# A fused two-layer metaformer: the first normalisation moved from token-major ScalarE work to channel-major GpSimd work

**Trace summary.** How to read it: one execution, slowest core, us unless ns; L and a number is a source line. 1 busy time by engine, 2 the same in 40 slices (tenths; PEclk the granted TensorE clock), 3 DMA queues, 4 the chain that set the end, 5 groups by cost and what they waited for, 6 DMA issues and landing times. The chain is left out here.

```text
span 5219.6 us, 76282 instructions
## 1 busy us (share of the span) xinstructions
PE 4365.1 (84%) x15697; PEld 2414.3 (46%) x15697; DVE 4103.1 (79%) x12864; ACT 1535.9 (29%) x3499; POOL 2079.6 (40%) x2514
## 2 busy tenths in 40 slices
PE   8999999999999999999969838776776776744777
PEld 4444444444444444444434326555555555522333
DVE  8999999999999999999968638777787787851444
ACT  2222222222222222222227624343343343420000
POOL 3333333333333333333310028667777677730000
PEclk9999999999999999999989869888898888867666
DMA  2333333333333333333369987676676776749899
GB/s 75 111 107 94 109 91 109 100 102 109 91 111 93 107 107 94 110 93 107 95 216 376 399 301 240 226 233 204 224 243 204 229 236 200 239 168 360 359 413 369
DMA packets 497466, 973.14 MB, mean 186 GB/s; under 512 B 111216, under 2 KB 113712, under 8 KB 484848
## 3 DMA queue, kind: packets, MB, share of 16 engines
q1 hardware_dynamic: 492528, 960.58, 55.3%
q0 software_dynamic: 4608, 9.58, 0.7%
HBM read 530.62 MB, written 439.35 MB: 186 GB/s over the span
## 5 line engine op out<-in xcount | busy, mean ns | idle before, releaser
L545 PE MATMUL psum<-basis,herm 128*128 128x512 f32 x4608 | 2147.2, 593 | 0.0
L545 PEld LDWEIGHTS psum<-basis,herm 128*128 128x128 f32 x4608 | 819.7, 191 | 738.1 <-issue 671.8
L701 DVE SCALAR_TENSOR_TENSOR basis<-z,basis 128x512 f32<-128x512 f32 x1792 | 1127.4, 675 | 0.0
L596 ACT ACTIVATE z<-psum 128x512 f32<-128x512 f32 x256 | 152.9, 597 | 1936.6 <-PE psum L531 1936.6
L624 POOL TENSOR_TENSOR rstd<-var_eps,minus_half 128x4 f32<-128x4 f32 x512 | 680.4, 1329 | 40.1
L1058 PE MATMUL psum<-band,blur_in 128*128 128x320 f32 (+4 forms) x2944 | 675.6, 384 | 0.0
L622 POOL TENSOR_TENSOR var_eps<-moments,eps_t 128x4 f32<-128x4 f32 x256 | 141.3, 552 | 1338.7 <-DVE moments L679 926.0
L1058 PEld LDWEIGHTS psum<-band,blur_in 128*128 128x128 f32 x2944 | 551.7, 213 | 116.5 <-issue 24.9
L1099 ACT ACTIVATE blur_in<-psum,shift_c,root 128x128 f32<-128x128 f32 x1024 | 385.3, 459 | 583.8 <-POOL shift_c L1148 578.1
L1039 PE MATMUL psum<-ident,x_ring 128*128 128x128 f32 x1024 | 207.8, 332 | 347.8 <-ACT tokens L1105 347.2
L674 DVE BATCH_NORM_STATS2 sub_stats<-psum 128x6 f32<-128x128 f32 x2048 | 451.3, 281 | 2.9 <-PE psum L562 1.7
(11 more groups left out here) (138 smaller groups left out, 5165.8 us busy)
## 6 DMA issues: line engine op xcount, KB each, us to landing
chunk<-wx_dram SPq DMA_DIRECT2D x40, 2048.0 KB, 19.7
token_dram<-tokens SPq DMA_DIRECT2D x256, 260.0 KB, 4.6
x_in<-in_x_dram SPq DMA_DIRECT2D x256, 256.0 KB, 3.0
x_dram<-x SPq DMA_DIRECT2D x256, 256.0 KB, 2.0
rstd_rows<-rstd_dram SPq DMA_DIRECT2D x256, 256.0 KB, 3.4
wx_dram<-wx SPq DMA_DIRECT2D x32, 2048.0 KB, 6.6
y_dram<-chunk SPq DMA_DIRECT2D x32, 2048.0 KB, 18.8
x_ring<-x_dram SPq DMA_DIRECT2D x256, 256.0 KB, 4.1
```

The costliest lines, as they stand in the source:

```text
L545: mm = pe.matmul(p_conv[c % 2][:], herm[:, k, :], basis[:, c % 2, k, :], start=(k == 0), stop=(k == DEG))
L701: dve.scalar_tensor_tensor(basis[:, k, d, :], z2[:, k, :], float(CENTRE[d]), basis[:, k, d - 2, :], ALU.subtract, ALU.mult).then_inc(basis ...
```

**Timings so far.**

| what | value |
|---|---|
| median of 3 runs | 5217.56 us (5215.13 to 5225.1) |
| profiled execution's own time | 5221.48 us |
| its span in the profile | 5219.6 us |
| mean granted TensorE clock | 0.908 |
| busy, whole span: PE, DVE, ACT, POOL | 84%, 79%, 29%, 40% |
| busy in 1500 to 2000 us (phase A): PE, DVE, ACT, POOL | 487.46, 457.19, 126.26, 183.54 of 500 us |
| granted clock, DMA share in that stretch | 1.00, 0.36 |

**Computes.**

```python
def _ln_c(v, eps=1e-6):                       # norm over the 128 channels
    m = jnp.mean(v, axis=1, keepdims=True)
    s = jnp.var(v, axis=1, keepdims=True)
    return (v - m) / jnp.sqrt(s + eps)

def _L0_conv_ref(x, weights):
    xf = x.reshape(B, C, H * W).transpose(0, 2, 1).reshape(-1, C)
    xf = jnp.tanh(xf) * (np.sqrt(2 * degree + 1) + EPS)
    hermite = _hermite_basis(xf, degree)      # 9 functions: exp(-x^2/2) times polynomials
    y = jnp.einsum('bid,iod->bo', hermite, weights)
    ...

x = x + _L0_conv_ref(_ln_c(x), L0_conv_weights)
t = _to_tokens(x)
t = t + _L0_ffn_ref(_ln_t(t), L0_ffn_W, L0_ffn_V, ...)   # Wx over all tokens, batch norm, a recurrence
...
```

**Change tried.** The root and the shift of the first norm are no longer applied in the token-major layout. VectorE writes the shift beside the root, both are stored to memory as two lines of 512, and come back as rows broadcast to all 128 partitions. GpSimd then normalises x where it lies, channel-major, with one multiplication and one addition of 128x512, and ScalarE takes tanh of the whole tile in one instruction. TensorE no longer turns z back; it turns x in the order of places that the lines need (every fourth token of the tile, a stride of four elements). The square, and the first odd basis function, read z from SBUF in place of PSUM. The ring of x has 16 slots in place of 8, the lead of the pipeline grows from three to five steps, and some semaphores of later phases are shared, which changes only the constants waited for. Cut from the diff: names of the new semaphores and scratch, and these constants.

```diff
@@ -123,15 +123,16 @@
         v_raw = sb("v_raw", [P, P], scope=scope_a)
         gam = sb("gam", [P, 1], scope=scope_a)
         bet = sb("bet", [P, 1], scope=scope_a)
-        X_RING = 8
+        X_RING = 16
         ROWS_RING = 4
         x_in = sb("x_in", [P, X_RING, TOK], scope=scope_a)
         sub_stats = sb("sub_stats", [P, 2, SUB, 6], scope=scope_a)
         moments = sb("moments", [P, 2, SUB, 2], scope=scope_a)
         var_eps = sb("var_eps", [P, 2, SUB], scope=scope_a)
-        rstd = sb("rstd", [P, 2, SUB], scope=scope_a)
-        shift = sb("shift", [P, 2, SUB], scope=scope_a)
-        z_tm = sb("z_tm", [P, 2, TOK], scope=scope_a)
+        lines = sb("lines", [P, ROWS_RING, 2, SUB], scope=scope_a)
+        line_rows = sb("line_rows", [P, ROWS_RING, 2, TOK], scope=scope_a)
+        z_in = sb("z_in", [P, 2, TOK], scope=scope_a)
+        z = sb("z", [P, 2, TOK], scope=scope_a)
         z2 = sb("z2", [P, 2, TOK], scope=scope_a)
         basis = sb("basis", [P, 2, DEG + 1, TOK], scope=scope_a)
         x1 = sb("x1", [P, 4, TOK], scope=scope_a)
...
@@ -145,7 +146,7 @@
         mean_var = sb("mean_var", [P, 2], scope=scope_a)
         bn_tmp = sb("bn_tmp", [P, 4], scope=scope_a)
         scope_a.close()
-        p_x, p_z, p_conv, p_x1, p_wx = (banks[0], banks[7]), (banks[1], banks[5]), banks[2:4], banks[4], banks[6]
+        p_x, p_conv, p_x1, p_wx = (banks[0], banks[7]), banks[2:4], banks[4], banks[6]
 
         weights_loaded = sem("weights_loaded")
         ones_set = sem("ones_set")
...
@@ -483,17 +487,37 @@
 
                 if has(-1):
                     store(x1_dram, x1, x1_ready, x1_stored, r, c - 1)
-                if has(5) and c >= -1:
-
-                    wait(sp, x_turned, r, c + 1)
-                    sp.sem_inc(passed, 1)
-                    sp.dma_start(x_in[:, (c + 5) % X_RING, :], x_tile(r, c + 5)).then_inc(x_loaded[(c + 5) % 4], 16)
+                if has(8) and c >= -4:
+
+                    wait(sp, x_turned, r, c + 4)
+                    sp.sem_inc(passed, 1)
+                    wait(sp, x1_ready, r, c - 8)
+                    sp.sem_inc(passed, 1)
+                    sp.dma_start(x_in[:, (c + 8) % X_RING, :], x_tile(r, c + 8)).then_inc(x_loaded[(c + 8) % 4], 16)
+                if has(4):
+                    k = c % ROWS_RING
+                    wait(sp, shift_ready, r, c + 4)
+                    sp.sem_inc(passed, 1)
+                    sp.dma_start(line_dram[k, :, :].rearrange("i (p s) -> p i s", p=P), lines[:, k, :, :])\
+                      .then_inc(lines_stored, 16)
                 if has(-2):
                     n = c - 2
                     k = n % ROWS_RING
                     wait(sp, rstd2_ready, r, n)
                     sp.sem_inc(passed, 1)
                     sp.dma_start(rstd_dram[k, :].rearrange("(p s) -> p s", p=P), rstd2[:, k, :]).then_inc(rstd2_stored, 16)
+                if has(4):
+                    k = c % ROWS_RING
+                    wait(sp, lines_stored, r, c + 4, per=16)
+                    sp.sem_inc(passed, 1)
+                    wait(sp, z_in_ready, r, c)
+                    sp.sem_inc(passed, 1)
+                    sp.dma_start(line_rows[:, k, :, :].rearrange("p i n -> p (i n)"),
+                                 line_dram[k, :, :].rearrange("i n -> (i n)").partition_broadcast(P))\
+                      .then_inc(lines_loaded[c % 2], 16)
+                if has(-2):
+                    n = c - 2
+                    k = n % ROWS_RING
                     wait(sp, rstd2_stored, r, n, per=16)
                     sp.sem_inc(passed, 1)
                     wait(sp, wx_ready, r, n - 3)
...
@@ -508,7 +532,7 @@
                            else wx_dram[bass.ds(2 * r + b, 1), :, :].rearrange("a p n -> p (a n)"))
                     sp.dma_start(dst, wx[:, b % 2, :]).then_inc(wx_stored[b % 2], 16)
 
-            pipeline(sp, step, U, 8, 5, 3)
+            pipeline(sp, step, U, 8, 8, 3)
 
             for k in range(2):
                 sp.wait_ge(x1_stored[k], 16 * (TILES // 2))
...
@@ -527,8 +551,9 @@
 
             def turn(bank, src, done):
 
+                by_place = src.rearrange("p (q j) -> p j q", j=SUB)
                 for j in range(SUB):
-                    mm = pe.transpose(bank[:, j * P:(j + 1) * P], src[:, j * P:(j + 1) * P], ident[:])
+                    mm = pe.transpose(bank[:, j * P:(j + 1) * P], by_place[:, j, :], ident[:])
                 mm.then_inc(done, 1)
 
             def step(r, c, has):
...
@@ -547,26 +572,16 @@
                     if k1 == DEG + 1:
                         mm.then_inc(conv_done, 1)
 
-                if has(1):
-                    wait(pe, z_ready, r, c + 1)
-
-                    wait(pe, basis_ready, r, c - 1, per=DEG, sub=1)
-                    wait(pe, z2_ready, r, c - 1)
-                    turn(p_z[(c + 1) % 2], z_tm[:, (c + 1) % 2, :], z_turned)
                 mix(0, 1)
                 if has(-1):
                     wait(pe, x1_ready, r, c - 1)
                     wait(pe, sub2_done, r, c - 2)
-                    by_place = x1[:, (c - 1) % 4, :].rearrange("p (q j) -> p j q", j=SUB)
-                    for j in range(SUB):
-                        mm = pe.transpose(p_x1[:, j * P:(j + 1) * P], by_place[:, j, :], ident[:])
-                    mm.then_inc(x1_turned, 1)
+                    turn(p_x1, x1[:, (c - 1) % 4, :], x1_turned)
                 mix(1, 3)
-                if has(3):
-                    n = c + 3
-                    if not isinstance(r, int) or n >= 0:
-                        pe.wait_ge(x_loaded[n % 4], 64 * r + 16 * (n // 4 + 1))
-                    wait(pe, z_ready, r, c + 1)
+                if has(5):
+                    n = c + 5
+                    pe.wait_ge(x_loaded[n % 4], 64 * r + 16 * (n // 4 + 1))
+                    wait(pe, sub_done, r, n - 2)
                     turn(p_x[n % 2], x_in[:, n % X_RING, :], x_turned)
                 mix(3, 5)
                 if has(-3):
...
@@ -575,33 +590,27 @@
                     pe.matmul(p_wx[:], w_c[:], x1[:, (c - 3) % 4, :], start=True, stop=True).then_inc(wx_done, 1)
                 mix(5, DEG + 1)
 
-            pipeline(pe, step, 16, 8, 3, 3)
+            pipeline(pe, step, 16, 8, 5, 3)
 
         def scalar_a(act):
             act.wait_ge(turned, 2)
             act.activation(v_t[:], banks[7][:, 0:P], ACT.Copy).then_inc(turned_used, 1)
 
-            def normalise(dst, func, src, scale, bias, done):
-                for j in range(SUB):
-                    at = slice(j * P, (j + 1) * P)
-                    ins = act.activation(dst[:, at], src[:, at], func, bias=bias[:, j:j + 1], scale=scale[:, j:j + 1])
-                ins.then_inc(done, 1)
-
             def step(r, c, has):
                 if has(1):
                     k = (c + 1) % 2
-                    wait(act, z_turned, r, c + 1)
+                    wait(act, z_ready, r, c + 1)
 
                     wait(act, conv_done, r, c - 1)
-                    act.activation(z2[:, k, :], p_z[k], ACT.Square).then_inc(z2_ready, 1)
+                    act.activation(z2[:, k, :], z[:, k, :], ACT.Square).then_inc(z2_ready, 1)
                     wait(act, z2_ready, r, c + 1)
                     act.activation(basis[:, k, 0, :], z2[:, k, :], ACT.Exp, scale=-0.5 * Z_SCALE ** 2)\
                        .then_inc(gauss_ready, 1)
                 if has(2):
                     k = c % 2
-                    wait(act, shift_ready, r, c + 2)
-                    wait(act, z_turned, r, c)
-                    normalise(z_tm[:, k, :], ACT.Tanh, p_x[k], rstd[:, k, :], shift[:, k, :], z_ready)
+                    wait(act, z_in_ready, r, c + 2)
+                    wait(act, basis_ready, r, c, per=DEG, sub=1)
+                    act.activation(z[:, k, :], z_in[:, k, :], ACT.Tanh).then_inc(z_ready, 1)
 
             pipeline(act, step, 16, 8, 2, 2)
 
...
@@ -631,12 +640,23 @@
                     inverse_root(r, n, moments2_ready, eps_t, moments2, var2_eps, eps2_added, rstd2[:, n % ROWS_RING, :],
                                  rstd2_ready)
                 if has(3):
+
                     n = c + 3
-                    if not isinstance(r, int) or n >= 2:
-                        alone(pool, z_ready, 16 * r + n - 1)
-                    inverse_root(r, n, moments_ready, eps_c, moments, var_eps, eps_added, rstd[:, n % 2, :], rstd_ready)
-
-            pipeline(pool, step, 16, 8, 3, 3)
+                    k = n % 2
+                    alone(pool, lines_loaded[k], 128 * r + 16 * (n // 2 + 1))
+                    wait(pool, z_ready, r, n - 2)
+                    pool.tensor_tensor(z_in[:, k, :], x_in[:, n % X_RING, :], line_rows[:, n % ROWS_RING, 0, :], ALU.mult)\
+                        .then_inc(z_scaled, 1)
+                    wait(pool, z_scaled, r, n)
+                    pool.tensor_tensor(z_in[:, k, :], z_in[:, k, :], line_rows[:, n % ROWS_RING, 1, :], ALU.add)\
+                        .then_inc(z_in_ready, 1)
```

(72 more changed lines are left out.)

**After the run.** The edit cost 3.4% of the run time.

The changed kernel takes 5399.03 us (median of 4 runs, 5389.68 to 5403.47), against 5220.88 us for the kernel before (the three runs named above and a fourth). The ratio is 1.0338, 95% interval 1.0325 to 1.0351: slower by about 178 us.

A forecast was written before the change was run, and what follows sets the result against it. A ring through GpSimd was to bound a tile: 3.37 + 2.04 + 3.2 + 2.1 = 10.7 us against 10.32. Some 250 tiles times 0.4 to 0.5 us, plus perhaps 8 us of fill, led to 5335 us (5160 to 5430).

The forecast's parts named there:

- the ring: Stage A, VectorE's shift through GpSimd's last root to the next shift: claimed to close at 10.7 us, longer than 10.32 a tile.
- the two GpSimd operations: GpSimd's two 128x512 operations in its step: priced at 1.53 us each, 3.2 us with about 0.15 of handover.
- The roots: GpSimd's step: 2.04 us from moments to the first-listed root's end, another 2.1 us for the second root with handover.
- The gain of the removed turn: Stage A: z's turn off TensorE (0.60 us a tile) and z squared earlier, priced at 0.4 us a tile, about 100 us.
- the earlier Gaussian: ScalarE squares z from SBUF earlier; most of VectorE's 0.48 us a tile wait was to return, within the 0.4 us priced.
- longer fill: Start of the pipeline: its deeper fill was expected to add perhaps 8 us.
- broadcast line: Lines broadcast through memory for the normalisation: prefetched a step ahead, with no wait for them expected.

**Why the direction was right and the mechanism wrong.**

**The main cause.** The changed kernel takes 5399.03 us in place of 5220.88 because GpSimd's new work holds back VectorE. The change puts two 128x512 GpSimd operations a tile, which read SBUF, beside VectorE's basis recurrence, whose seven operations a tile read two SBUF inputs (the square of z and an earlier basis function). One of these in each tile was held back by over a microsecond (1758 ns at most, 690 before), and the mean of the seven rose from 675 to 845 ns, which is 7 x 0.17 = 1.19 us a tile. With the square of z put into PSUM, so that each has one SBUF input, and nothing else of the change undone, the mean is 674 ns and the kernel takes 0.9960 of the time before in place of 1.0338 (5216.95 us against 5238.64). With the two GpSimd operations alone added to the kernel before, on data that nothing reads, it takes 1.0274 (5377.76 us).

For the 128x512 operations the numbers have the form of a lock held for a whole operation, not of shared bandwidth. In the timeline of one tile of the changed kernel GpSimd's addition begins at 1505.80, while a basis operation that began at 1505.47 is running, and lasts 1.59 us: 0.33 of wait and the 1.26 that it takes undisturbed. The next basis operation begins at 1506.19 and takes 1.75 us in place of 0.68. The Trainium skill, "SBUF — State Buffer", section "Who interferes with whom", says that a VectorE instruction with two SBUF inputs contends with a GpSimd instruction that reads SBUF, that one with at most one SBUF input, outside VectorE's two-port modes, does not, and that the lock is exclusive; the runs here agree (845 against 674 ns). The same section says that DMA never contends with a compute engine; here with the square in PSUM the transfers of the change are all still there, and VectorE's 674 ns show no cost of them.

GpSimd's 128x4 operations do not follow that form. In the kernel before they already ran beside the recurrence:

```profile
1500.06 1.86 DVE L701 SCALAR_TENSOR_TENSOR basis<-z,basis 128x512 f32<-128x512 f32 x3
1500.22 0.56 POOL L622 TENSOR_TENSOR var_eps<-moments,eps_t 128x4 f32<-128x4 f32 x1 [5.46 <-DMA rstd_dram<-rstd]
...
1500.86 1.33 POOL L624 TENSOR_TENSOR rstd<-var_eps,minus_half 128x4 f32<-128x4 f32 x1
```

The root stands there at 1.33 us and the addition at 0.56, against 1.01 and 0.20 with the square in PSUM, so GpSimd waits; but no basis operation of that kernel takes over 690 ns in 800 to 2400 us, so VectorE does not wait for the microsecond that a root lasts. What a GpSimd operation costs VectorE is thus not its duration alone; which part of it holds VectorE back was not tried.

**The step that failed: the ring.** The forecast was that a ring of waits would set the time of a tile: VectorE's shift, its moments of the second norm, GpSimd's roots and normalisation, and the next shift, which waits for the last root. Its sum was 10.7 us, 0.38 above the 10.32 of a tile before (the time was then worked out with 0.4 to 0.5), with 7.3 us of it on GpSimd; that VectorE's own operations would get longer beside GpSimd's was put at nothing. In one tile of the changed kernel VectorE's part of the ring is 3.28 us (1510.02 to 1513.30), GpSimd's 6.97 (1502.45 to 1509.42): 10.25 us, under the 10.93 of a tile, and the root was ready 0.6 us before VectorE came to it; in 146 tiles VectorE is idle 2.4 us in all before the shift. The two GpSimd operations were priced at 1.53 us from an addition with a strided input; on these contiguous tiles the undisturbed one is 1.26. The roots and the additions of eps were priced from rows that already held a wait for VectorE: with the square in PSUM the roots fall from 1342 to 1017 ns and the additions from 554 to 200, and GpSimd's part is 5.20 us (1504.42 to 1509.62). Moving the shift behind the moments, and so out of the ring, made no kernel faster: 1.0621 against 1.0338 of the time before, and with the square in PSUM 0.9983 against 0.9960.

**The gain of the removed turn was priced too high.** I took 0.4 us a tile for the turn of z off TensorE and the earlier Gaussian. With the square in PSUM, where the collisions are gone, a tile takes 10.19 us against 10.32: 0.13 us. TensorE is still busy 483.25 of 500 us there (1000 to 1500 us). VectorE's own work a tile is what it was (9.42 us against 9.44 in 800 to 2400 us), so that only its idle 0.88 us could be saved, and 0.77 of it is left, 0.29 as a wait for the Gaussian (0.48 before). What keeps the rest was not followed up.

**The sum as it was.** -0.13 us for the removed turn and +0.74 for the collisions (10.93 against 10.19) make 0.61 us a tile, 156 us for 256 tiles. On VectorE's side the same 0.61 are 1.13 us more of busy time a tile (10.57 against 9.44) less 0.52 of idle time that it took up (0.88 to 0.36). The sum of x and the convolution first runs at 51.70 us in place of 35.77, 16 us of longer fill; I had put 8. Together that is 172 us; phase B in fact begins 164.8 us later (2850.66 against 2685.82 us), of 176.9 us between the two spans. The other 12 us lie in phases whose work is the same, and their cause stays open. The forecast was slower by 115 us, 178 were measured. That the direction came out was luck: the ring was not reached, and a delay that the sum did not hold took a tile to 10.93 us, 0.2 above the ring's forecast.

**What held.** In 800 to 2400 us of the changed kernel GpSimd waits for no broadcast line, and ScalarE's Gaussian came early enough (0.9 us of wait in 146 tiles), though for a VectorE that was itself late.

**What to carry to other kernels.**

Before work is moved to GpSimd, look at what VectorE does in the same microseconds: here two 1.26 us GpSimd operations a tile cost 1.2 us of VectorE's time, nearly all of it where the second met operations with two SBUF inputs; beside operations with one input in PSUM they cost nothing that shows (674 ns). If VectorE is near its limit, put one of its inputs into a free PSUM bank: here that made no operation longer (674 against 675 ns). A sum of durations along a ring finds a limit only if the durations still hold once the operations run side by side; put next to each engine's chain the operations of the other that meet it.

**What the hardware showed.**

- A GpSimd operation's duration in the profile contains its wait for VectorE: the addition of 128x4 stands at 0.55 us in phase A of the kernel before and 0.20 with the square in PSUM, the root at 1.33 and 1.01. The roots of the kernel before were thus held back already, though they held back no basis operation beyond 690 ns. A duration that differs for one form between two phases is a sign of such a wait: operations of 128x4 stand at 0.20 us in phase C of the kernel before.
- GpSimd can wait for more than one operation of VectorE: in the changed kernel with the shift moved later in VectorE's step, the same 128x4 addition took 1.83 us beside three basis operations issued back to back.
- A GpSimd addition of 128x512 fp32 takes 1.52 us in phase C, where one input is read with a stride, and 1.26 us on contiguous tiles; that the stride makes the difference was not tried.
